# Last two transposed groups between the gram steps, unit 0 reordered, layer 2 behind the fourth gram in the last unit

### What does this kernel compute?

```python
e = stack([tbl_f[ids[:, f]] for f in range(26)], axis=1)        # 2048 x 26 x 128
combined = concatenate([dense[:, None, :], e], axis=1)          # 27 vectors a sample
interactions = einsum('bfd,bgd->bfg', combined, combined)       # the gram of each sample
z = concatenate([dense, interactions[:, iu, ju]], axis=1)       # 128 + 351 pairs
h = concatenate([z, dense], axis=1)                             # 607
h = maximum(h @ W_top1 + b_top1, 0)                             # 512
h = maximum(h @ W_top2 + b_top2, 0)                             # 256
y = h @ W_top3
```

### What does the change do?

In every unit the transposed groups are spread over the lookups k = 1, 2, 4, 5, 7 and 9, as they were in unit 0 alone; the last two, (1, 2) and (1, 3), come behind the first and the second gram step. In unit 0 the weight pieces are cut in the order 0, 2, 1, 3, 4, 5 and at other places, SyncE loads pieces 3 to 5 before it writes the first gram, VectorE adds the two parts of piece 5 in a step of its own (`add_tail`), and ScalarE converts the ids of unit 1 earlier. In the last unit layer 2 of the unit before runs behind the fourth gram, then `last_dense`, then layer 3. WARM goes from 54 to 28.

```diff
-        T_AFTER = {0: (0, 0), 1: (0, 1), 2: (0, 2), 3: (0, 3), 4: (1, 0), 5: (1, 1), 6: (1, 2), 7: (1, 3)}
-        T_FIRST = {1: (0, 0), 2: (0, 1), 4: (0, 2), 5: (0, 3), 7: (1, 0), 9: (1, 1)}
-        T_LATE = [(1, 2), (1, 3)]
+        T_AFTER = {1: (0, 0), 2: (0, 1), 4: (0, 2), 5: (0, 3), 7: (1, 0), 9: (1, 1)}
         FLOAT_AFTER = {1: 2, 3: 3, 5: 4}
-        PIECE_AFTER = {0: 2, 1: 3, 2: 4, 3: 5}
+        FLOAT_OF_1 = {2: 3, 5: 4}
+        PIECE_ORDER = [0, 2, 1, 3, 4, 5]
-        WARM = 54
+        WARM = 28
...
# SyncE
                 load_dense(u + 1)
+                if u == 0:
+                    for i in range(ZC, PIECES):
+                        load_piece(i)
                 write_gram(u)
                 if u == 0:
-                    load_piece(3)
-                    load_piece(4)
-                    sp.wait_ge(w_lo_done, 2)
+                    sp.wait_ge(w_lo_done, PIECE_ORDER.index(1) + 1)
                     sp.wait_ge(s_ones, 1)
                 read_pairs(u)
-                if u == 0:
-                    load_piece(5)
...
# VectorE
+            def add_tail():
+                i = PIECES - 1
+                src, _, _ = piece_of(i)
+                dve.wait_ge(s_piece[i], PIECE_COMES[i])
+                nc.vector.tensor_tensor(src, src, piece[TAIL_AT], ALU.add).then_inc(s_sum, 1)
...
-            for i in range(2):
-                cut_piece(i)
...
                 cut_dense(u)
+                if u == 0:
+                    cut_piece(0)
+                    cut_piece(2)
...
-                    if u == 0 and k in PIECE_AFTER:
-                        cut_piece(PIECE_AFTER[k])
+                    if u == 0 and k == 0:
+                        cut_piece(1)
+                    if u == 0 and k == 1:
+                        cut_piece(3)
+                        cut_piece(4)
+                        add_tail()
+                    if u == 0 and k == 2:
+                        cut_piece(5)
...
# ScalarE, last unit
                     gram_out(u, 0, 0)
+                    turned(u, 1, 2)
                     hidden_1(u - 1, 0)
                     gram_out(u, 0, 1)
+                    turned(u, 1, 3)
                     hidden_1(u - 1, 1)
                     gram_out(u, 1, 0)
+                    gram_out(u, 1, 1)
                     hidden_2(u - 1)
-                    gram_out(u, 1, 1)
                     result(u - 1)
...
# ScalarE, other units
                 gram_out(u, 0, 0)
+                if u == 0:
+                    cut_piece(0)
+                    cut_piece(2)
+                turned(u, 1, 2)
                 if u:
                     hidden_1(u - 1, 0)
+                else:
+                    to_float(1, 1)
                 gram_out(u, 0, 1)
+                turned(u, 1, 3)
                 if u:
                     hidden_1(u - 1, 1)
                 else:
-                    for t, g in T_LATE:
-                        turned(0, t, g)
-                    cut_piece(0)
+                    cut_piece(1)
+                    to_float(1, 2)
                 gram_out(u, 1, 0)
                 if u:
                     hidden_2(u - 1)
                 else:
-                    cut_piece(1)
+                    cut_piece(3)
+                    cut_piece(4)
                 gram_out(u, 1, 1)
-                to_float(u + 1, 1)
+                if u:
+                    to_float(u + 1, 1)
...
# TensorE, last unit
                     grams(u, 0, 0)
+                    turn(u, 1, 2)
                     layer_1(u - 1, 0)
                     grams(u, 0, 1)
+                    turn(u, 1, 3)
                     layer_1(u - 1, 1)
                     grams(u, 1, 0)
+                    grams(u, 1, 1)
                     layer_2(u - 1)
-                    grams(u, 1, 1)
+                    last_dense()
                     layer_3(u - 1)
-                    last_dense()
                     keep_busy()
...
# TensorE, other units
                 grams(u, 0, 0)
                 if u:
+                    turn(u, 1, 2)
                     layer_1(u - 1, 0)
                 else:
                     look_up(1, 0)
+                    turn(0, 1, 2)
                 grams(u, 0, 1)
+                turn(u, 1, 3)
                 if u:
                     layer_1(u - 1, 1)
-                else:
-                    for t, g in T_LATE:
-                        turn(0, t, g)
                 grams(u, 1, 0)
```

More of the change, by code:

```diff
@@ L228, in load_piece @@
                 if i >= 3:
-                    sp.wait_ge(w_lo_done, [0, 0, 0, 1, 3, 5][i])
+                    sp.wait_ge(w_lo_done, [0, 0, 0, 1, 2, 5][i])
                 if i < ZC:
@@ L389, in cut_piece @@
                 src, hi, lo = piece_of(i)
[L390 to L393, removed]
+                dve.wait_ge(w_hi_done, PIECE_ORDER.index(i) + 1)
                 nc.vector.tensor_tensor(lo, src, hi.bitcast(fp32), ALU.subtract).then_inc(w_lo_done, 1)
+            def add_tail():
[3 more added lines that the diff above has]
+                nc.vector.tensor_tensor(src, src, piece[TAIL_AT], ALU.add).then_inc(s_sum, 1)
             def cut_h(u, a):
@@ L580, in _ @@
                     looked_up(0, k - 2)
-                    if k - 2 in T_FIRST:
-                        turned(0, *T_FIRST[k - 2])
+                    if k - 2 in T_AFTER:
+                        turned(0, *T_AFTER[k - 2])
             to_float(1, 0)
@@ L615, in _ @@
                 else:
-                    cut_piece(1)
+                    cut_piece(3)
+                    cut_piece(4)
                 gram_out(u, 1, 1)
-                to_float(u + 1, 1)
+                if u:
+                    to_float(u + 1, 1)
+                floats = FLOAT_AFTER if u else FLOAT_OF_1
                 for k in range(NX):
@@ L622, in _ @@
                         turned(u + 1, *T_AFTER[k])
-                    if k in FLOAT_AFTER:
-                        to_float(u + 1, FLOAT_AFTER[k])
+                    if k in floats:
+                        to_float(u + 1, floats[k])
                     elif k == NX - 3:
                         to_float(u + 2, 0)
-                    if u == 0 and k in PIECE_AFTER:
-                        cut_piece(PIECE_AFTER[k])
+                    if u == 0 and k == 1:
+                        cut_piece(5)
                     if k == PAIRS_AFTER:
@@ L774, in _ @@
                 look_up(0, k)
-                if k in T_FIRST:
-                    turn(0, *T_FIRST[k])
+                if k in T_AFTER:
+                    turn(0, *T_AFTER[k])
             for u in range(U):
```

### Where does the old version spend its time?

How to read it: one execution, slowest core, us unless ns; L and a number is a source line. 1 busy time by engine, 2 the same in 40 slices (tenths; PEclk the granted TensorE clock), 3 DMA queues, 4 the chain that set the end, 5 groups by cost and what they waited for, 6 DMA issues and landing times.

```text
span 378.7 us, 14538 instructions
## 1 busy us (share of the span) xinstructions
PE 338.0 (89%) x6331; PEld 322.1 (85%) x6331; DVE 191.0 (50%) x710; ACT 214.1 (57%) x304; POOL 255.7 (68%) x264
## 2 busy tenths in 40 slices
PE   3878677759899998999899999999999899998897
PEld 1878566759789998999789998999899888998897
DVE  5968521756516862377217751577238631771111
ACT  4747532857338853587238843785368724884222
POOL 6778777777777777777777777777777777730000
PEclk9969986698999999999999999999999999999999
DMA  7965632863425633546326642553355422610330
GB/s 210 254 155 166 208 92 72 260 180 88 105 73 197 165 87 86 174 113 162 85 68 210 158 107 67 198 152 100 81 198 127 132 59 67 213 50 4 92 92 1
DMA packets 34240, 48.36 MB, mean 128 GB/s; under 512 B 19770, under 2 KB 21690, under 8 KB 34177
## 3 DMA queue, kind: packets, MB, share of 16 engines
q1 hardware_dynamic: 25084, 30.53, 27.0%
q0 software_dynamic: 8192, 16.79, 16.9%
q10 hardware_dynamic: 901, 0.11, 0.2%
HBM read 36.91 MB, written 10.49 MB: 125 GB/s over the span
## 4 chain that ended last, share of the span: by engine, by line
POOL 59%; PE 20%; issue 19%; DMA 2%; ACT 0%
POOL emb L339 59%; PE op L648 6%; PE wp L657 5%; PE gp L677 3%; PE gp L705 2%; PE tp L666 1%; DMA emb<-in_tbl,idx 1%; PE wp L759 1%; DMA idx<-in_ids 1%; PE op L690 0%; PE wp L729 0%; PE gp L690 0%; PE op L691 0%; PE op L692 0%; PE tp L692 0%
## 5 line engine op out<-in xcount | busy, mean ns | idle before, releaser
L339 POOL DMA_INDIRECT emb<-in_tbl,idx x256 | 254.8, 995 | 79.5 <-issue 77.7
L380 DVE TENSOR_SCALAR hot<-idx_hot 125x256 fp32r<-125x256 f32 x640 | 148.7, 303 | 74.8 <-PE op L648 64.5
L648 PE MATMUL op<-hot,tab_hi 125*128 125x256 f32 x640 | 171.9, 304 | 14.3 <-DVE hot L380 14.3
L648 PE MATMUL op<-hot,tab_lo 125*128 125x256 f32 x640 | 165.1, 294 | 0.0
L648 PEld LDWEIGHTS op<-hot,tab_hi 125*128 125x128 f32 x640 | 129.0, 202 | 16.3 <-DVE hot L380 16.0
L648 PEld LDWEIGHTS op<-hot,tab_lo 125*128 125x128 f32 x640 | 129.3, 202 | 0.0
L472 ACT ACTIVATE embT<-tp 128x512 f32<-128x512 f32 x64 | 83.4, 1306 | 5.1 <-PE tp L666 5.1
L472 ACT ACTIVATE embT<-op 128x256 f32<-128x256 f32 x80 | 55.9, 698 | 31.1 <-PE op L648 28.5
L677 PE MATMUL gp<-embT 128*32 128x27 f32 x4096 | 54.7, 196 | 11.5 <-issue 5.4
L677 PEld LDWEIGHTS gp<-embT 128*32 128x32 f32 x4096 | 45.8, 110 | 21.6 <-issue 17.4
L472 ACT ACTIVATE gram<-gp 128x432 f32<-128x432 f32 x32 | 30.3, 945 | 59.6 <-PE gp L677 59.6
(11 more groups left out here) (103 smaller groups left out, 267.3 us busy)
## 6 DMA issues: line engine op xcount, KB each, us to landing
idx_hot<-in_ids_hot SPq DMA_DIRECT2D x35, 256.0 KB
scratch<-gram SPq DMA_DIRECT2D x7, 864.0 KB, 3.7
emb<-in_tbl,idx POOLq DMA_INDIRECT x256
scratch<-gram SPq DMA_DIRECT2D x7, 416.0 KB, 5.0
spare<-scratch SPq DMA_DIRECT2D x77, 27.0 KB
emb<-in_tbl SPq DMA_DIRECT2D x4, 448.0 KB
gram<-in_tbl SPq DMA_DIRECT2D x3, 448.0 KB
spare<-in_tbl SPq DMA_DIRECT2D x3, 448.0 KB
```

The costliest lines, as they stand in the source:

```text
L339: nc.gpsimd.indirect_dma_start(emb[t][:, f, :], None, tables[f], bass.IndirectOffsetOnAxis(ap=idx[:, u * TILES + t, f:f + 1], axis=0),).th ...
L380: last = nc.vector.tensor_scalar(hot[n % 2][:, c, :], ids_of, float(c), None, ALU.is_equal)
L648: last = nc.tensor.matmul(op[n % 2][:, 0:N], part_of[:, k, c, :], hot[n % 2][:, c, :], start=(c == 0 and part_of is tab_hi), stop=(c == VC ...
```

### How fast was the old version?

| | us |
|---|---|
| median of 3 runs | 384.92 |
| profiled execution | 380.56 |
| its span | 378.7 |
| TensorE busy | 338.0 (89%) |
| GpSimd busy | 255.7 (68%) |
| ScalarE busy | 214.1 (57%) |
| VectorE busy | 191.0 (50%) |
| TensorE idle, released by a one-hot row | 14.3 |
| TensorE idle, released by a gather | 5.7 |

### What happened to the run time?

Faster: a run takes 3.0% less time than it did.

The kernel after takes 371.38 us, the median of 4 runs (370.19 to 373.42); four runs of the kernel before beside it have a median of 383.64 us. The ratio is 0.9697, with a 95% interval of 0.9655 to 0.9738. The profiled execution took 370.19 us, with a span of 368.4 us, 10.3 less than before.

A forecast was written before the change was run, and what follows sets the result against it. The prediction took GpSimd's gathers, 41.6 us a unit, as the pace TensorE mostly follows, and the rest after the last gather as what ends late; 2.9 + 7 + 4 - 2, about 12 us, gave 372.5 us, range 366 to 379.

The forecast's parts named there:

- less work behind the last gather: Last unit: only one transpose group, half of layer 1 and two grams follow the last gather; fourth gram 15 us earlier.
- ScalarE's later reads: End of kernel: ScalarE does layer 2's and 3's evictions before its half of the last reads, costing 2 us.
- The gathers as the second clock: All units: GpSimd never waits for a buffer, needs 41.6 us per unit of 32 gathers, and TensorE mostly follows.
- Unit 0: Stretch from 60 to 85 us: the reorder brings ids, one-hot rows and last weight piece sooner, recovering 6 to 8 us.
- Running ahead of the gathers: Units in between: TensorE running ahead gives under 1 us a unit over five units, some 4 us.
- Layer 2 behind the fourth gram: Last unit: layer 2 no longer stands ahead of the fourth gram, giving 2.9 us.
- The slower case: Unit 1: VectorE waiting for the last weight piece and SyncE held stall it, giving 389 us; slower by over 2% 0.05.

### Why was the prediction right?

The forecast was 372.5 us (366 to 379), and 371.38 us was measured. Its mechanisms held: less work behind the last gather, and a unit 0 that brings TensorE there in time. That the number came so near is partly luck. The sum had four terms: 7 us from unit 0, 4 from running ahead of the gathers, 2.9 from layer 2, less 2 for ScalarE's later reads. They make 11.9 us, which from 384.92 gives 373.0 and not the 372.5 that was stated. Between the two traces the four measure 9.66, 0.75, 0.84 and -0.95 us, together 10.3. All four had the wrong size, and the errors cancelled in part; and the medians lie 12.3 us apart, where what the other 2 us are no trace shows.

**The main cause** is a head start and the room to keep it; alone, the first is worth nothing that the times show, and the second 1%. The new order of unit 0 lets TensorE reach unit 1's first gram 9.7 us sooner (89.08 against 98.74 us). The transposed groups, spread later, with the last two behind the first and second gram step, let it go on past the gathers, so that the last unit's first gram still comes 10.4 us sooner (334.60 against 345.01 us). With the new order of unit 0 alone the kernel took 384.61 us against 383.88 for the kernel before (ratio 1.0047, interval 0.9983 to 1.0112): TensorE waited 8.4 us for gathers in unit 1, and the head start was gone at its first gram (98.72 us). With the groups moved alone it took 378.24 us (0.9897). With both, and layer 2 still ahead of the fourth gram, it took 371.89 us (0.9757, interval 0.9687 to 0.9826), where the product of the two would be 0.9944.

**The gathers as the second clock: held, up to the change.** The forecast read from GpSimd's row that it never waits for a buffer and needs 41.6 us for a unit's 32 gathers, and that TensorE follows it. In the trace a unit's gathers take 41.1 us behind unit 0 (the mean of 41.6 holds the slower unit 0), and TensorE takes 41.05 us a unit from unit 1's first gram to unit 7's. With unit 0 reordered alone, what TensorE wins is given back at the next gathers. After the change the step no longer holds as the forecast had it. It let the last gather, landing near 339 us, set the end, with the fourth gram done at 344.8. The last gather landed at 340.5 us and the fourth gram was done at 348.5: behind the last gather it took 8.0 us where the forecast had 5.7, since TensorE also stood still for 1.97 us inside the grams, which the sum had at their busy time alone. With the last eight gathers left out the kernel took 372.0 us (ratio to before 0.9759), so they no longer hold it up by the 10 us that eight gathers take.

**Unit 0: right place, too small.** The forecast took 6 to 8 us from the stretch between 60 and 85 us, which held 6.5 us without matmuls at a clock of 0.77. It was 9.7 us up to unit 1's first gram. Before, then after, from 60 us to that gram (length, each engine's busy us with TensorE first, TensorE's clock, DMA):

```profile
60.00:98.70 38.70, 30.68 (x435) 29.49 (x435) 23.62 (x89) 22.19 (x33) 29.55 (x31) 0.81 0.52 153
60.00:89.00 29.00, 25.67 (x427) 24.40 (x426) 19.34 (x77) 17.96 (x27) 22.30 (x23) 0.93 0.55 164
```

TensorE's idle time in it fell from 8.0 to 3.3 us, mostly waits for one-hot rows (7.0 to 1.4). Its busy time fell from 30.7 to 25.7 with nearly the same matmuls, at a granted clock of 0.93 instead of 0.81. So half of the head start is waiting that is gone, and the other half is clock.

**Running ahead of the gathers: too large.** The forecast gave it 4 us over the units in between. Between the first grams of units 1 and 7 the kernel after gained 0.75 us (245.52 against 246.27 us); with the groups moved and no head start it gained 2.8 (243.47). Most of the difference stands in unit 2, where TensorE waited 1.4 us for the last group and then ran at a lower clock: from the second to the third gram it took 8.6 us there, and 5.0 in unit 1. That the sum counted one reserve twice, since a unit's gathers take about as long as TensorE's own work and time won at the start leaves less to win later, fits these numbers but was not tried by itself.

**Layer 2 behind the fourth gram: 2.9 us gained and 2 lost was the forecast; less of both.** From the last unit's first gram eviction to its fourth it is 14.01 us, against 14.85 before. The 2.9 us of layer 2 are out of it, but two transpose groups (0.65 us each), a wait of 1.7 us for a gather and the stop of 1.97 us came in. From the fourth eviction to the end of the span it is 19.8 us, against 18.8. The loss is there, and its cause is only partly the one that was named. SyncE's timeline in the kernel after (start us, us, operation) shows the store of the fourth gram behind the reads of tile 0:

```profile
345.54 5.56 SPq L190 DMA_DIRECT2D spare<-scratch  x15
351.19 0.34 SPq L270 DMA_DIRECT2D scratch<-gram  x1
351.58 0.43 SPq L271 DMA_DIRECT2D scratch<-gram  x1
354.21 2.92 SPq L190 DMA_DIRECT2D spare<-scratch  x8
```

ScalarE's timeline in the same kernel shows its own reads starting in the same instant as SyncE's last ones:

```profile
348.61 0.98 ACT L480 ACTIVATE gram<-gp 128x432 f32<-128x432 f32 x1 [2.32 <-PE gp L696]
...
353.74 0.52 ACT L480 ACTIVATE pairs_hi<-spare 118x384 fp32r<-118x384 f32 x1
354.21 2.69 ACTq L190 DMA_DIRECT2D spare<-scratch  x7
```

The gram is in its buffer at 349.59 us, and its store is issued at 351.19, when SyncE has got rid of 15 reads; in the kernel before, the store went out at 360.84, right behind the eviction. ScalarE's evictions would have held its own reads until about 354.2 in any case, so the two delays lie beside each other. What the move is worth in all is open: with layer 2 and the 54 transposes put back the kernel took 371.89 us against 371.38, and the intervals of the two ratios overlap. In that trace the store went out at 351.33 us, as late as in the kernel after.

**The slower case did not come.** The forecast's way to 389 us was VectorE waiting for the last weight piece between one-hot rows, and SyncE held before the first gram store. VectorE did wait, 4.1 us up to 70 us in the kernel after, but TensorE's waits for one-hot rows from 60 to 89 us came to 1.4 us. SyncE's first gram store went out at 67.02 us against 66.63 before.

### What carries over to other kernels?

Where two engines run at nearly the same pace (here 41.1 and 41.05 us a unit), time won at the start is worth only as much as the place of the next meeting point allows: take out the early stall and move the meeting point later, together, and test each half by itself before dropping it. Two traces side by side name the place where the time first appears, not the part of the change that keeps it. When a stage is shortened in front of a store, look at what the storing queue has to issue just then.

### What did the hardware show?

**A wait can cost twice, and need not.** With unit 0 reordered alone, TensorE stood 2.73 us before a transpose, and the lookup behind it ran at a granted clock of 0.50 from 87.5 to 89.8 us, the lower of its two levels (1.2 of 2.4 GHz). In unit 2 of the kernel after, a wait of 1.36 us was followed by a clock of 0.50 for 2.8 us. The Trainium skill, in "TensorE: Matmul & The Clock Gate", section "HAM oscillation — how this bites in real kernels", says that a wait for a DMA can drop the clock so that the next work starts slow; these two stretches agree. But not every such wait does it: after the 1.69 us before the last unit's group (1, 2) in the kernel after, the stretch that followed kept the full clock. The stretch behind the wait in unit 2, then this one (the clock is the third number from the right):

```profile
136.40:142.50 6.10, 5.95 (x154) 5.59 (x153) 1.01 (x3) 1.78 (x2) 4.58 (x6) 0.77 0.22 56
334.60:349.60 15.00, 11.75 (x449) 11.23 (x450) 2.01 (x4) 7.24 (x8) 2.50 (x3) 1.00 0.24 73
```

With layer 2 put back, the same wait at the same place (1.70 us) was followed by a clock of 0.66 over 5.0 us. The transposes and layer 1 behind it, from the chain of that kernel, took 5.05 us, and 3.50 in the kernel after:

```profile
334.97 1.03 PE tp L685 x4
335.99 4.02 PE wp L676 x24
```

**TensorE stops inside rows of short products.** In every kernel here it stood still for 1.5 to 2.2 us at least once inside a row of gram products that waits for nothing shown (1.97 us in the kernel after, 2.15 us with the last gathers left out). The DMA records of the traces show something beside these stops. On the queue that the page calls instruction,

```profile
q8 instruction: 50, 0.82, 0.9%
```

a packet of 16 KB comes about every 4 us while grams run. Of the stops of 0.5 us and more that the profile puts down to "issue" between 60 and 362 us, 33 in the six traces, every one ended 1.25 to 1.58 us after the end of such a packet; TensorE's idle times that another engine ended lie anywhere from 0.3 to 18.6 us behind one. Of 12 more in unit 0 (40 to 60 us) nine do. This fits TensorE running out of instructions there, but no run changed it, so it is not shown.

The gather waits in units 2 and 7 of the kernel after, of the one with layer 2 put back and, in unit 2, of the one without the last gathers also end 1.15 to 1.18 us behind such a packet. In these five the last of the group's landing signals came 1.0 to 2.3 us behind all the others (335.84 against 334.14 us in unit 7 of the kernel after, where TensorE had come at 334.19). So they are waits for one late piece of a gather, and not for the pace of the gathers; what made it late was not tried.
